# Memory attention's mask rows multiplied from four strips of partitions, and the kept input added inside the last layers

**Profiler page.** How to read it: one execution, slowest core, us unless ns; L and a number is a source line. 1 busy time by engine, 2 the same in 40 slices (tenths; PEclk the granted TensorE clock), 3 DMA queues, 4 the chain that set the end, 5 groups by cost and what they waited for, 6 DMA issues and landing times. The chain is left out here.

```text
span 4086.8 us, 87779 instructions
## 1 busy us (share of the span) xinstructions
PE 3833.4 (94%) x34540; PEld 3141.2 (77%) x34540; DVE 2589.3 (63%) x4911; ACT 2064.5 (51%) x3809; POOL 1882.5 (46%) x1668
## 2 busy tenths in 40 slices
PE   8886998989985999999999999999999999999996
PEld 4564554889864888888888888888888888888885
DVE  3456553754445766776677766776667766776663
ACT  2332554322234655665556555665556555655552
POOL 0011222000016765666566666666566656665651
PEclk9987787999957999999999999999999999999998
DMA  2000000100002100210011100220012100210101
GB/s 91 1 1 13 1 1 1 53 32 11 1 17 64 46 24 20 61 53 24 20 37 53 45 23 21 58 56 24 20 32 59 44 20 24 59 55 20 25 21 54
DMA packets 102007, 131.47 MB, mean 32 GB/s; under 512 B 27839, under 2 KB 73186, under 8 KB 101602
## 3 DMA queue, kind: packets, MB, share of 16 engines
q1 hardware_dynamic: 101602, 125.86, 11.1%
HBM read 63.62 MB, written 4.19 MB: 17 GB/s over the span
## 5 line engine op out<-in xcount | busy, mean ns | idle before, releaser
L2010 POOL TENSOR_TENSOR l_rot<-l_raw,l_turn 128x256 f32<-128x256 f32 x384 | 310.2, 808 | 590.5 <-ACT l_raw L1941 570.1
L2019 POOL TENSOR_TENSOR l_norm<-l_norm,l_minus_half 128x16 f32<-128x16 f32 x192 | 567.5, 2956 | 10.2
L1800 PE MATMUL psum<-l_wq_hi,l_xT_hi 128*128 128x512 f32 x1152 | 504.5, 438 | 26.2 <-DVE l_xT_lo L2050 12.0
L2016 POOL TENSOR_TENSOR l_qr<-l_qr,l_rot 128x512 f32<-128x512 f32 x384 | 493.9, 1296 | 35.0 <-DVE l_qr L2059 7.2
L1802 PE MATMUL psum<-l_wq_hi,l_xT_lo 128*128 128x512 f32 x1152 | 457.5, 397 | 0.0
L1801 PE MATMUL psum<-l_wq_lo,l_xT_hi 128*128 128x512 f32 x1152 | 456.0, 396 | 0.0
L2079 DVE TENSOR_REDUCE l_smax<-psum 128x4 f32<-128x512 f32 x384 | 247.3, 685 | 237.8 <-PE psum L1835 237.8
L1964 ACT COPY l_probT<-psum 128x512 f32<-128x512 f32 x384 | 215.9, 591 | 279.1 <-PE psum L1843 279.1
L1873 PE MATMUL psum<-l_wo,l_oT 128*128 128x256 f32 x1536 | 347.2, 379 | 1.5 <-ACT l_oT L1969 1.5
L2059 DVE TENSOR_TENSOR l_qr<-psum,l_turn 128x512 f32<-128x512 f32 x384 | 262.4, 684 | 124.3 <-ACT l_raw L1941 124.2
L1873 PEld LDWEIGHTS psum<-l_wo,l_oT 128*128 128x128 f32 x1536 | 291.2, 190 | 45.0 <-ACT l_oT L1969 1.9
(11 more groups left out here) (297 smaller groups left out, 9118.9 us busy)
## 6 DMA issues: line engine op xcount, KB each, us to landing
l_v_even<-l_v_odd SPq DMA_DIRECT2D x168, 264.0 KB, 3.8
l_stage<-L_ffn_Wqkv SPq DMA_DIRECT2D x72, 256.0 KB, 3.0
ex_w<-L_ffn_w SPq DMA_DIRECT2D x16, 512.0 KB, 4.6
l_wo<-L_ffn_Wo SPq DMA_DIRECT2D x6, 1024.0 KB, 5.6
l_xs<-x_all SPq DMA_DIRECT2D x96, 64.0 KB
l_xs<-x_all SPq DMA_DIRECT2D x96, 63.5 KB
xa_wkv<-L_xattn_Wkv SPq DMA_DIRECT2D x2, 2048.0 KB, 14.7
l_stage<-L_ffn_W SPq DMA_DIRECT2D x12, 341.0 KB, 4.4
```

Source lines behind the costliest of these rows:

```text
L1800: nc.tensor.matmul(dst, xT_tile(xT_hi, d, t), wq_hi[:, d, cut], start=(d == 0), stop=False)
L2010: nc.gpsimd.tensor_tensor(r3[:, :, 0:HALF], q3[:, :, HALF:DH], sn[:, :, 0:HALF].to_broadcast([P, 8, HALF]), ALU.mult)
L2016: nc.gpsimd.tensor_tensor(qr[:, n % 4], qr[:, n % 4], rot[:, n % 2], ALU.add).then_inc(add_done, 1)
L2019: nc.gpsimd.tensor_tensor(norm[:, n % 4], norm[:, n % 4], minus_half[:], ALU.pow).then_inc(pow_done, 1)
```

**Timings so far.**

| what | us |
|---|---|
| median of 3 runs | 4090.24 |
| profiled execution: its time; its span | 4088.54; 4086.8 |
| PE, DVE, ACT, POOL busy over the span | 3833.4, 2589.3, 2064.5, 1882.5 |
| memory attention, 1127 to 1228: PE, DVE, ACT busy; granted clock | 81.65, 41.77, 34.99; 0.50 |
| ScalarE's four activations into `ma_xn` at a batch boundary, from 1191.73 | 2.08 |
| local layers, 3950 to 4060: PE, DVE busy; granted clock | 101.81, 56.78; 0.97 |
| closing stage: load to landing; add of 128x1024 (four of each) | 3.8; 1.23 |
| residual add of one tile, 128x256 | 0.42 |

**Computes.**

```python
x = x + L0_xattn(layernorm(x), ctx)
x = x + L0_ffn(layernorm(x))                  # causal attention, top-2 of 8 experts
x = x + L1_xattn(ctx, layernorm(x), mask, b)  # memory attention, below
x = x + L1_ffn(layernorm(x))                  # six local layers: attention, then gated ffn

# memory attention, 8 heads of 32, 64 keys
logits = einsum('bhqd,bhkd->bhqk', Q, K) + b[0]
logits = logits + -1e30 * (1.0 - mask)
weights = softmax(logits); out = einsum('bhqk,bhkd->bhqd', weights, V)
# local layers
for i in range(6):
    x = attn_layer(shift_tokens(x), ...) + x
    x = ffn_layer(shift_tokens(x), ...) + x
```

**Patch.** The row of mask and bias is copied to partitions 32, 64 and 96 beside partition 0, and bank r gets its product from strip r. `x_kept` is loaded once, into the part of SBUF that held the projection weights, after the last chunk of products has read them; VectorE adds it tile by tile behind the last residual adds (14 tiles behind tile 93, then tiles 94 and 95), and the stores go out in six groups from the local layers' own block. The closing stage `finish` is gone.

```diff
-        ones = sb("ones", [1, P])
+        ones = sb("ones", [P, P])
-        row = sb("row", [1, B, 2, M])
+        row = sb("row", [P, B, 2, M])
...
-                pe.wait_ge(masked, 3)
+                pe.wait_ge(masked, 3 + R - 1)
...
                         for r in range(R):
-                            nc.tensor.matmul(bank[r][:, 0:DC * M], ones[:], row[:, b].rearrange("p c m -> p (c m)"), start=True, stop=False, skip_group_check=True)
+                            nc.tensor.matmul(bank[r][:, 0:DC * M], ones[r * MD:r * MD + 1], row[r * MD:r * MD + 1, b].rearrange("p c m -> p (c m)"), start=True, stop=False, skip_group_check=True)
...
-                nc.vector.tensor_scalar(row[:], mask[:, :, None, :].to_broadcast([1, B, 2, M]), bias, None, ALU.add).then_inc(masked, 1)
+                nc.vector.tensor_scalar(row[0:1], mask[:, :, None, :].to_broadcast([1, B, 2, M]), bias, None, ALU.add).then_inc(masked, 1)
+                dve.wait_ge(masked, 3)
+                for r in range(1, R):
+                    nc.vector.tensor_copy(row[r * MD:r * MD + 1], row[0:1]).then_inc(masked, 1)
...
+        kept = wq_hi[:].bitcast(F32).rearrange("p c n -> p (c n)")[:, 0:NT * D]
...
+                    if (kind, n) == ("v_mix", TILES - 1):
+                        sp.wait_ge(chunk_full, 6 * TILES)
+                        sp.dma_start(kept, w["x_kept"]).then_inc(kept_in, 16)
+                for group in (range(0, 4), range(4, 8), range(8, 12), range(12, 14), range(14, 15), range(15, 16)):
+                    b, t = group[0] // T, group[0] % T
+                    sp.wait_ge(kept_added, group[-1] + 1)
+                    sp.dma_start(out[b, t * P:(t + len(group)) * P].rearrange("(t p) d -> p t d", p=P), x[:, group[0]:group[-1] + 1]).then_inc(stored, 16)
+                sp.wait_ge(stored, 16 * 6)
...
                         nc.vector.tensor_tensor(x[:, n % NT], x[:, n % NT], out_bank(kind, n)[:, 0:D], ALU.add).then_inc(done, 1)
+                        if kind == "ffn" and n >= TILES - 3:
+                            dve.wait_ge(kept_in, 16)
+                            for i in range(NT - 2) if n == TILES - 3 else range(n % NT, n % NT + 1):
+                                dve.wait_ge(xf_done, TILES - NT + i + 1)
+                                nc.vector.tensor_tensor(x[:, i], x[:, i], kept[:, i * D:(i + 1) * D], ALU.add).then_inc(kept_added, 1)
...
-def finish(nc, mem, w, out):
...
-        local_layers(nc, mem, w)
-        finish(nc, mem, w, out)
+        local_layers(nc, mem, w, out)
```

**After the run.** The kernel now needs 0.9% less time.

The changed kernel takes 4053.47 us, median of 4 runs (4049.14 to 4057.14), against 4089.27 us (4087.79 to 4092.77) for the kernel before, median of 4 runs: a ratio of 0.991, 95% interval 0.9898 to 0.9923. The profiled execution has a span of 4053.2 us, where the one of before had 4086.8.

What follows compares the result with a forecast made beforehand. The prediction took memory attention to be bound by one chain of waits, not by an engine's total. From 4090.2 us it took 18 us there and 18 us at the kernel's end, giving 4054 us, range 4045 to 4067.

Steps and rivals of the forecast that it cites:

- 18 and 18: Net savings in us forecast for memory attention's row products and for the end of the kernel behind the local layers.
- Memory attention is one chain of waits, so the row products count in full: Memory attention: one chain binds, not an engine's total; rounds of 6.01 us, so the row products' saving is all on it.
- 1.45 us saved a round: Memory attention: eight row product records over four strips take about 0.6 us instead of 2.07, in 16 rounds, 23 us.
- Some 1.2 us lost at each of three boundaries between batch elements: Memory attention: ScalarE's four activations (2.08 us) hold up the earlier exponential some 1.2 us; 3.6 us lost in all.
- About 1.2 us for the copies of the mask row: Start of memory attention: three new row copies ahead of the first statistics, 0.3 to 0.47 us each, cost about 1.2 us.
- The closing stage: 18 us: Kernel end: one further add (0.4 us) and a store follow the last residual add, ending about 4067.6; net 18 us saved.
- The fourteen adds delay TensorE by 1 us: Behind tile 93: the adds hold VectorE some 5 us during the last hidden tiles, delaying TensorE about 1 us.
- The 2 MB load would be through ahead of the next shifted inputs: Local layers: the load runs ten us before the next shifted inputs and should be finished by then.
- The strongest way to the other side: Strips run serially (1.2 us added), and a clock drop behind tile 93 costs some 25 us: 4098 us; chance of slower 0.01.

**Why the prediction was right, and which of its terms were off.**

The kernel became 35.8 us faster, from 4089.27 to 4053.47 us, for two separate reasons. With the row products spread over four strips (groups of 32 partitions), and nothing else, it took 15.6 us less; with the kept input loaded and added inside the local layers, and nothing else, it took 21.9 us less. The forecast was 4054 us, as 18 and 18; the two mechanisms were right, but the halves were off by about 3 us each in opposite directions. That the sum came out to within 1 us is luck.

- **Memory attention is one chain of waits, so the row products count in full.** Right. In a plain round TensorE waits 1.23 us for the exponential before its transposes, before and after, and the round (one tile, row products to row products) fell from 6.01 to 4.77 us when the row products' head start on the scores fell from 2.00 to about 0.75 us. With two strips instead of four the row products took 1.23 us and the round 5.17. That staircase (2.07, 1.23, 0.81 us for one, two, four strips) shows side-by-side work in different strips, and serial work within one. The Trainium skill, TensorE: Matmul & The Clock Gate, Part 3, says that products with few rows run at the same time when their operands lie in different groups of 32 partitions; the trace agrees.
- **1.45 us saved a round.** This step was too large: 1.26 us. The estimate took the eight records, two deep, at 0.26 us each, as 0.6 us; they took 0.81. By the runs with one, two and four products in line in a strip, each product in line costs 0.42 us, and another 0.39 us of the row part does not depend on their number. Over 16 rounds it is 20.2 us rather than 23.
- **Some 1.2 us lost at each of three boundaries between batch elements.** The size was right, the reason was not. The exponential held up by ScalarE's four activations was named. In fact the boundary round runs through the statistics of the next batch element, the power on GpSimd, the normalising activations and TensorE's transposes of them. From the start of these statistics to the next row products it is 8.2 us before and after, and the row products of the tile in between run beside it. The exponential did wait for the activations (it ran from 1164.84 to 1165.45), but TensorE reached its transposes only at 1165.89, behind those of the normalised rows. TensorE's idle time ahead of these transposes grew from 0.39 to 1.65 us, just the 1.26 us that the row products gave free. The boundary round stayed at 7.05 and 7.03 us. Three times 1.26 is 3.8 us.
- **About 1.2 us for the copies of the mask row.** Right: three copies of 0.42 us, and 1.26 us more from the stage's first operation on VectorE to the first row product (11.83 to 13.09 us). Memory attention won 20.2 - 3.8 - 1.3 = 15.1 us, where 18 were forecast.
- **The closing stage: 18 us.** This term was too small: 21.5 us. The last residual add now starts 3.8 us before the end of the span instead of 25.3. The forecast put 5.65 us between the end of that add and the end of the span: 0.4 for one more add, and 5.25 from the last store's issue to the end; it took 3.4 us. The 5.25 were read from the kernel before, where four stores of 512 KB were queued behind one another and landed 4.6 us (median) after issue. (There the last issue began at 4080.6, and not near 4081.5 as the forecast has it: 6.2 us before the end.) The last store now has 128 KB and nothing ahead of it; it was issued at 4050.4, 2.8 us before the end, and stores of this size landed in 1.7 us. That is 2.3 us of the miss, and the next step gives 0.8.
- **The fourteen adds delay TensorE by 1 us.** Too much: 0.2 us. They hold VectorE for 4.78 us just when it should take the first hidden tiles, and it then catches up on four of them with short waits. From the residual add of tile 93 to that of tile 95, the last, it is 14.50 us, and 14.51 with the closing part alone; with all the adds put at the end it is 14.29, as in the kernel before. At the end they cost: the end came 10.5 us behind the last residual add, and the kernel took 25.8 us less than the one before, not 35.8.
- **The 2 MB load would be through ahead of the next shifted inputs.** It was not quite: it was issued at 3993.88 and landed 11.1 us later, 2 us after the first of these inputs was issued at 4002.92. It did no harm. From that issue to the statistics that read the input it is 5.52 us, and 5.47 in the kernel before; and from the residual add behind the load's issue (3995.84) to that of tile 93 it is 39.04 us in both.
- **The strongest way to the other side** was strips that run serially and a fall of the clock behind tile 93. Neither happened. Behind tile 93 the granted clock was 1.00 (4035 to 4049.4, and 4047.3 to 4061.5 in the kernel before), the 2.4 GHz level, so the price of 25 us for such a fall was not put to the test. In the 11 us ahead of it the clock was partly at the lower level, 0.69 in the mean, but just so in the kernel before. Memory attention ran at 0.50 in both.

**What to carry to other kernels.**

Where a stage is a chain of waits, look for the operations on it that stand in line for one strip of partitions: here the four small products of a round, spread over four strips, shortened it by all that they saved, for the price of three small copies ahead of the stage. It pays only where the chain runs through it; where another chain sets a round, here the statistics at a batch boundary, the saving turns into idle time of TensorE. A closing stage that loads, adds and stores should be taken apart: what is known early is loaded early, the tiles that are final are added and stored while the last ones are still computed (6.7 us here), and only the last small tile is left behind the last product.

**What the runs showed that was not expected.**

- The local layers, the same work in all, took from 2837.2 to 2841.0 us in six profiled executions (from the last weight load of the row products to the last residual add): 2839.2 before, 2841.0 changed, 2837.7 with the strips alone, 2839.4 with the closing part alone, 2837.2 with two strips, 2840.7 with the late adds. The strips alone had one of the short times and the whole change the longest. Of the 1.7 us that the changed kernel seemed to lose there, 1.5 had arisen by the residual add at 3987.78, ahead of the load of the kept input and of every other operation of the closing part; only the last 0.2 us belong to the fourteen adds. What the 1.5 us come from stays open. A part of the spread is the clock: with two strips TensorE's granted clock between the residual add of tile 93 and the one before it was 0.71, and the stretch took 5.85 us; in the kernel before and the changed one it was 0.55, and 6.94 us.
- Two small operations of VectorE took about three times as long in one kernel as in the other, beside operations of GpSimd. The changed kernel's timeline at the start of memory attention:

```profile
1117.01 0.34 DVE L1428 CAST ma_mask<-moe_inT 1x256 f32<-1x256 int32 x1 [0.94 <-PEq L42]
...
1117.15 1.13 POOL L1397 MEMSET ma_values<- 128x1056 f32 x1
1117.39 1.03 DVE L1430 TENSOR_SCALAR ma_mask<-ma_mask 1x256 f32<-1x256 f32 x1
...
1118.34 1.04 POOL L1400 COPY ma_values<-moe_inT 128x1024 f32<-128x1024 f32 x1
1118.46 1.20 DVE L1432 TENSOR_SCALAR ma_row<-ma_mask,moe_inT 1x512 f32<-1x512 f32 x1
```

  The row's addition took 1.20 us beside GpSimd's copy and ended 0.28 us after it; in the kernel before it came later than that copy and took 0.47 us. There the cast took 1.26 us instead of 0.34:

```profile
1115.74 1.26 DVE L1428 CAST ma_mask<-moe_inT 1x256 f32<-1x256 int32 x1 [0.94 <-PEq L42]
```

  The cast overlaps GpSimd's memset of `ma_values` in both kernels, so the overlap alone does not decide it; it took 1.26 us in both kernels with the narrow `ones` tile and 0.34 in all four with the wide one, and why is not shown. The two shifts cancel to 0.1 us, so the copies are the only net cost. The Trainium skill, SBUF — State Buffer, Who interferes with whom, says that VectorE, in some of its operations, and GpSimd use one pair of ports, which the one that comes first holds for its whole instruction while the other is blocked. That the row's addition ends just behind GpSimd's copy, and took 0.47 us where it did not overlap one, agrees with it; no run here was made to test it.
